# First layer: exponentials of two blocks in one instruction over a ring of 21 places without gaps; a chunk's maximum made right behind its last blocks' moves

## The chip, the cores and the metric
The kernel runs on 8 cores of one Trainium2 chip, one launch, with no exchange between cores. Each core computes half of one of four images. The metric is the device time of the slowest core in microseconds. A core has TensorE (PE, with its weight loads PEld), VectorE (DVE), ScalarE (ACT), GpSimd (POOL) and the DMA queues of SyncE (SP); each runs its own instruction stream, and semaphores order them.

## The reference
Two attention layers over x of 4 images, 256 channels and 64 x 64 places (hw = 4096). Layer 0 takes its softmax over the whole 4096 x 4096 matrix of an image, layer 1 over each row.
```python
# layer 0 (per image)
q, k, v = conv1x1(x, Wq, bq), conv1x1(x, Wk, bk), conv1x1(x, Wv, bv)   # 64 channels each
energy = einsum('bcn,bcm->bnm', q, k)
att = softmax(energy.reshape(b, hw * hw), axis=-1).reshape(b, hw, hw)
x = gamma * conv1x1(einsum('bcm,bmn->bcn', v, att), Wo, bo) + x
# layer 1: q, k of 32 channels, v of 256
attention = softmax(einsum('bdi,bdj->bij', q, k), axis=-1)
x = gamma * einsum('bcj,bij->bci', v, attention) + x
```

## The kernel before
Layer 0 is cut into 8 chunks of 512 columns of the energy matrix, and a chunk into 16 blocks of 128 x 1024 (two groups of 128 rows), 128 blocks in all. For a block:
- TensorE makes the energies: `energy0`, four products (L565) into two banks of PSUM.
- VectorE moves them to SBUF, into one of 21 places of a ring, and takes the lanes' maxima in the same instruction: `evacuate0` (L1189), with a separate accumulator read.
- ScalarE replaces them by their exponentials in place and sums them: `exp0` (L909, an ACTIVATE and an accumulator read). The bias is the chunk's negated maximum, the same for all of its blocks.
- The exponentials are split in a high part `phi`, rounded to fp32r (`round0`: ScalarE L917, VectorE L1245, GpSimd L1103), and a low part `plo`, the rest (VectorE L1261, GpSimd L1109). There are four slots of each, so a `round0` waits for the `attend0` of four blocks before.
- TensorE multiplies the values with both: `attend0`, four products (L584).

VectorE rounds blocks with i % 8 == 7, ScalarE the others (`hi_on`); GpSimd makes `plo` of even blocks, VectorE of odd ones (`lo_on_pool`), and GpSimd waits for VectorE's `plo` of the block before its own. From block 109 (`LAST`) on, ScalarE, GpSimd and VectorE take `phi` in turn, and VectorE all of `plo`.

The ring has 21 places, which lie scattered: eight where the second layer's values will be, eight in the tiles of x, four in `prob`, one over the weights. `AHEAD` is 19: in iteration i (even) VectorE moves blocks i + 19 and i + 20, into places whose blocks are through. TensorE in iteration i makes the energies of block i + 21, then attends block i. The three buffers of energies in PSUM let it be at most three blocks ahead of VectorE's moves.

The maximum of a chunk: behind the move of its last block VectorE reduces the 16 maxima per lane (lane_max, L1194); TensorE turns this column into a row in all lanes (`turn_max`, L575, two passes); VectorE reduces and negates it (`negate_max`, L1199), and ScalarE's first exponential of the chunk waits for that (`neg_set`). In iteration i with (i + 19) % 16 == 15 TensorE does `turn_max` ahead of `energy0(i + 21)`, and VectorE does `negate_max` at the end of iteration i + 1, behind its `plo`.

ScalarE in iteration i: exponential of block i + 1, `phi` of block i, and at i % 16 == 4 the move of the last chunk's product to SBUF (`move_out0`, L922, 512 columns). At the end of the layer it also moves projected columns (L929, 1024 columns). The order on each engine is the order of the program.
Of the kernel before, what the change touches and what calls it, by code (L numbers as in the profile page):

```python
# [30 lines left out]
P = 128  # L31
# [22 lines left out]
PLACES = ([(IN_VALUES, 0), (IN_VALUES, 1)] + [(IN_X, n) for n in range(NC)] + [(IN_PROB, s) for s in range(SLOTS)]  # L54
          + [(IN_VALUES, s) for s in range(2, VALUES_PLACES)] + [(IN_WEIGHTS, 0)])
# [10 lines left out]


# [32 lines left out]
def hi_on(i):  # L100

    if i < LAST:
        return ON_DVE if i % 8 == 7 else ON_ACT
    return (ON_ACT, ON_POOL, ON_DVE)[(i - LAST) % 3]
# [96 lines left out]
def build(nc, x, weights, wo0, percol, ident_d, out):  # L201
    ctx = ExitStack()
    with ctx:
# [6 lines left out]

        xs = sb("xs", [P, NC, CT, BANK], F32)

        qs = sb("qs", [P, N], F32R)
        ks = sb("ks", [P, N], F32R)
        prob = sb("prob", [P, SLOTS, WIDE], F32)
# [25 lines left out]
        with nc.sbuf_tensor("ring_weights", [P, WIDE], F32) as ring_weights:  # L241
            pass
        w0 = sb("w0", [P, 2, W0], F32R)
        w0_hi, w0_lo = w0[:, 0, :], w0[:, 1, :]
# [41 lines left out]
        with nc.sbuf_tensor("ring_values", [P, VALUES_PLACES, WIDE], F32) as ring_values:  # L286
            pass
        v_high = sb("v_high", [P, NT * C], F32R)
# [12 lines left out]
        def ring(i):  # L301

            kind, index = PLACES[i % RING]
            if kind == IN_VALUES:
                return ring_values[:, index, :]
            if kind == IN_X:
                return xs[:, index, :, :].rearrange("p k n -> p (k n)")
            return prob[:, index, :] if kind == IN_PROB else ring_weights[:, :]
# [41 lines left out]
        neg_set = sem("neg_set")  # L350
        s0_exp = sem("s0_exp")
# [64 lines left out]
        y_ready = sem("y_ready")  # L416

# [85 lines left out]
        def _(pe):  # L503
# [134 lines left out]
            for i in range(BLOCKS):  # L638
                if i + AHEAD < BLOCKS and (i + AHEAD) % U0 == U0 - 1:
                    turn_max((i + AHEAD) // U0)  # L640
                if i + E_AHEAD < BLOCKS:
                    energy0(i + E_AHEAD)
                if i in WO_AT:
                    project_out(WO_AT[i])
                if i == BLOCKS - 1:

                    pe.wait_ge(lanes_sum, 1)
                    pe.wait_ge(s0_out, NC - 1)
                    mm(ps[:, 0, 0:1], ones[:, 0:1].to_broadcast([P, P]), lane_sum[:, 0:1],
                       start=True, stop=True).then_inc(sum_full, 1)  # L650
                attend0(i)
# [206 lines left out]
        def _(act):  # L858
# [44 lines left out]

            def exp0(i):
                n, u = divmod(i, U0)
                if u == 0:

                    act.wait_ge(neg_set, n + 1)
                nc.scalar.activation(ring(i), ring(i), ACT.Exp, bias=neg_max[:, n:n + 1],  # L909
                                     accum_out=sums[:, i:i + 1]).then_inc(s0_exp, 1)  # L910

            def round0(i):
                act.wait_ge(s0_exp, i + 1)
                if i >= SLOTS:

                    act.wait_ge(s0_av, i - SLOTS + 1)
                nc.scalar.copy(phi[:, i % SLOTS, :], ring(i)).then_inc(hi_act, 1)  # L917
# [15 lines left out]
            exp0(1)  # L933
# [3 lines left out]
            for i in range(BLOCKS):  # L937
                if 1 <= i < BLOCKS - 1:
                    exp0(i + 1)
                if hi_on(i) == ON_ACT:  # L940
                    round0(i)
                if i % U0 == MOVE_AT and i > U0:
                    move_out0(i // U0 - 1)
                if i == SHARES_AT:

                    act.wait_ge(all_max, 1)
                    nc.scalar.activation(share[:], neg_max[:], ACT.Exp, bias=neg_all[:],
                                         scale=-1.0).then_inc(shares_set, 1)
                if i in WO_MOVE_AT:
                    move_wo(WO_MOVE_AT[i])  # L950
# [106 lines left out]
        def _(pool):  # L1057
# [38 lines left out]
            for i in range(BLOCKS):  # L1096
                if hi_on(i) == ON_POOL:
                    pool.wait_ge(s0_exp, i + 1)
                    if i >= SLOTS:

                        pool.wait_ge(s0_av, i - SLOTS + 1)
                    settled(pool)
                    nc.gpsimd.tensor_scalar(phi[:, i % SLOTS, :], ring(i), 1.0, 0.0,  # L1103
                                            ALU.mult, ALU.add).then_inc(hi_pool, 1)
# [47 lines left out]
        def _(dve):  # L1152
            nc.vector.memset(ones[:], 1.0).then_inc(consts_set, 1)

# [47 lines left out]
            def sum_exponentials():  # L1202

                dve.wait_ge(s0_exp, BLOCKS)
# [36 lines left out]
            def round0(i):  # L1241
                dve.wait_ge(s0_exp, i + 1)
                if i >= SLOTS:
                    dve.wait_ge(s0_av, i - SLOTS + 1)
                nc.vector.tensor_copy(phi[:, i % SLOTS, :], ring(i)).then_inc(hi_dve, 1)  # L1245

            for i in range(BLOCKS):
                if i % 2 == 0:

                    for ahead in (i + AHEAD, i + 1 + AHEAD):  # L1250
                        if ahead < BLOCKS:
                            evacuate0(ahead)
                if i == 2:
# [9 lines left out]
                last = i - 1 + AHEAD  # L1263
                if i % 2 and last < BLOCKS and last % U0 == U0 - 1:
                    negate_max(last // U0)
# [246 lines left out]
```

## Time and profile before
| | us |
|---|---|
| median of 3 runs | 616.75 (615.26 to 616.76) |
| profiled execution, its own time | 616.62 |
| its span, slowest core (core 5) | 614.8 |
| spans of the 8 cores | 610.6 to 614.8 |

| engine | busy us | share of the span |
|---|---|---|
| TensorE | 578.5 | 94% |
| VectorE | 496.7 | 81% |
| ScalarE | 490.1 | 80% |
| GpSimd | 279.3 | 45% |

A row of the timeline gives the start in us from the start of the span, the duration, the engine, the line, the operation, output and input, and in brackets the idle time of the engine before it with what ended it. The recorded duration of one instruction can reach over the start of the next on the same engine; the pitch from start to start is what it costs the engine. The recorded duration can also hold a wait.

### The profile page before, as it was taken

Reading aid. Unit: us, or ns where it says so; the run is one execution under the profiler, and the core shown is the slowest. Engines: PE = TensorE matmul, PEld = TensorE weight load, DVE = VectorE, ACT = ScalarE, POOL = GpSimd, SP = SyncE. Lnnn points to the kernel's source line nnn. Section 1 sums busy time; section 2 is a strip of 40 time slices with the busy share of each in tenths; the row PEclk is TensorE's granted clock in tenths of the full one; section 3 lists DMA queues with packets and bytes.
Section 4 is the critical chain, followed back from the end, with each engine's and each line's share of the span. In section 5 each row is a group of like instructions: output and inputs, shape, how many; then the busy total and the mean of one; then the engine's idle time right before and its main releaser. Section 6 shows DMA issues by size and latency. Waiting matters only on the chain.

```text
span 614.8 us, 7122 instructions; the slowest of 8 cores (610.6 to 614.8 us)
## 1 busy us (share of the span) xinstructions
PE 578.5 (94%) x2510; PEld 452.6 (74%) x2510; DVE 496.7 (81%) x626; ACT 490.1 (80%) x666; POOL 279.3 (45%) x126
## 2 busy tenths in 40 slices
PE   4998999999999999997999989999999999998996
PEld 3776777777777777774667877778788878886885
DVE  3898999999999999999888759886766778765334
ACT  4986999999999999999969435556788868884662
POOL 0862466656566665654349515966466500000000
PEclk9999999999999999999999979999999999998999
DMA  8200000000000000008000000000000002002000
GB/s 244 84 2 1 0 1 0 3 0 1 0 2 0 1 0 1 1 0 254 22 2 1 1 1 0 2 0 1 1 18 0 2 0 52 35 18 51 1 1 35
DMA packets 5494, 12.89 MB, mean 21 GB/s; under 512 B 1362, under 2 KB 1618, under 8 KB 5458
## 3 DMA queue, kind: packets, MB, share of 16 engines
q1 hardware_dynamic: 5458, 12.43, 7.1%
q8 instruction: 20, 0.33, 0.2%
q14 instruction: 16, 0.13, 0.1%
HBM read 10.29 MB, written 2.11 MB: 20 GB/s over the span
## 4 chain that ended last, share of the span: by engine, by line
PE 51%; ACT 30%; issue 9%; DVE 7%; POOL 2%; DMA 1%; SPq 0%; DVEq 0%; POOLq 0%
PE ps L759 28%; ACT phi L917 14%; ACT xs L909 6%; ACT ring_values L909 5%; PE ps L746 5%; PE ps L658 4%; PE ps L515 3%; ACT prob L909 3%; PE ps L711 3%; PE ps L565 2%; PE ps L584 2%; PE ps L604 2%; DMA xs<-x_in 1%; PE ps L667 1%; PE ps L693 1%
## 5 line engine op out<-in xcount | busy, mean ns | idle before, releaser
L1382 DVE TENSOR_TENSOR plo<-prob,phi 128x1024 fp32r<-128x1024 f32 x64 | 89.9, 1404 | 34.0 <-ACT prob L1038 34.0
L584 PE MATMUL ps<-phi,v_low 128*128 128x512 f32 x256 | 107.0, 418 | 10.9 <-POOL plo L1109 7.7
L1029 ACT ACTIVATE phi<-ps 128x1024 fp32r<-128x1024 f32 x64 | 65.7, 1027 | 63.8 <-PE ps L746 63.5
L565 PE MATMUL ps<-ks,qs 128*128 128x512 f32 x256 | 102.4, 400 | 0.9 <-DVE v_low L1163 0.8
L584 PE MATMUL ps<-plo,v_low 128*128 128x512 f32 x256 | 100.9, 394 | 0.0
L565 PE MATMUL ps<-v_low,qs 128*128 128x512 f32 x256 | 100.6, 393 | 0.0
L1149 POOL TENSOR_TENSOR att<-att,prob 128x1024 f32<-128x1024 f32 x30 | 74.0, 2467 | 39.8 <-DVE plo L1382 39.5
L1299 DVE TENSOR_REDUCE unit_neg<-ps 128x1 f32<-128x1024 f32 x48 | 58.7, 1223 | 37.8 <-PE ps L658 37.5
L584 PEld LDWEIGHTS ps<-phi,v_low 128*128 128x128 f32 x256 | 48.0, 188 | 36.3 <-POOL plo L1109 18.5
L759 PE MATMUL ps<-phi,v_low 128*128 128x512 f32 x256 | 70.2, 400 | 4.1 <-DVE att L1444 1.9
L1109 POOL TENSOR_TENSOR plo<-xs,phi 128x1024 fp32r<-128x1024 f32 x21 | 50.6, 2412 | 43.4 <-DVE plo L1261 27.5
L759 PE MATMUL ps<-phi,v_high 128*128 128x512 f32 x256 | 69.7, 396 | 0.0
L1038 ACT ACTIVATE prob<-ps 128x1024 f32<-128x1024 f32 x64 | 65.3, 1020 | 0.0
L1189 DVE TENSOR_SCALAR_CACHE_REDUCE ring_values<-ps 128x1024 f32<-128x1024 f32 x50 | 60.4, 1219 | 4.2 <-PE ps L565 3.4
L1109 POOL TENSOR_TENSOR plo<-ring_values,phi 128x1024 fp32r<-128x1024 f32 x20 | 48.3, 2415 | 31.5 <-DVE plo L1261 18.9
L759 PEld LDWEIGHTS ps<-phi,v_low 128*128 128x128 f32 x256 | 48.5, 191 | 16.6 <-ACT phi L1029 4.8
L1189 DVE TENSOR_SCALAR_CACHE_REDUCE xs<-ps 128x1024 f32<-128x1024 f32 x48 | 58.2, 1219 | 3.1 <-PE ps L565 2.4
L909 ACT ACTIVATE ring_values<-ring_values,neg_max 128x1024 f32<-128x1024 f32 x50 | 58.0, 1161 | 1.4 <-DVE neg_max L1199 1.4
L565 PEld LDWEIGHTS ps<-ks,qs 128*128 128x128 f32 x256 | 48.0, 187 | 14.3 <-DVE v_low L1163 1.6
L909 ACT ACTIVATE xs<-xs,neg_max 128x1024 f32<-128x1024 f32 x48 | 55.7, 1161 | 0.6 <-DVE neg_max L1199 0.6
L759 PEld LDWEIGHTS ps<-phi,v_high 128*128 128x128 f32 x256 | 48.0, 188 | 10.9
L565 PEld LDWEIGHTS ps<-v_low,qs 128*128 128x128 f32 x256 | 48.1, 188 | 10.7
(149 smaller groups left out, 1159.3 us busy)
## 6 DMA issues: line engine op xcount, KB each, us to landing
xs<-x_in SPq DMA_DIRECT2D x16, 512.0 KB, 5.3
y_out<-xs SPq DMA_DIRECT2D x8, 256.0 KB, 2.1
att<-z_dram SPq DMA_DIRECT2D x4, 256.0 KB, 4.6
att<-w_parts SPq DMA_DIRECT2D x1, 384.0 KB, 13.6
att<-w_parts SPq DMA_DIRECT2D x1, 256.0 KB, 5.7
wo0s<-w_o SPq DMA_DIRECT2D x1, 128.0 KB, 13.4
ident<-identity SPq DMA_DIRECT2D x1, 64.0 KB, 8.4
z_dram<-rzg SPq DMA_DIRECT2D x4, 2.0 KB, 3.9
```

Source lines behind the costliest of these rows:

```text
L565: last = mm(dst[:, j, :], qs[:, t * P:(t + 1) * P], k0[:, cols(n)], start=k0 is ks, stop=k0 is k0lo)
L584: last = mm(ps[:, n % 2, :], v0[:, 2 * u + j, :], part[:, i % SLOTS, j * BANK:(j + 1) * BANK], start=u == 0 and j == 0 and part is phi, st ...
L759: return mm(ps[:, 4 + k, :], v1(2 * u + j)[:, 0, lo, k * P:(k + 1) * P], part[:, u % SLOTS, j * BANK:(j + 1) * BANK], start=u == 0 and j = ...
L909: nc.scalar.activation(ring(i), ring(i), ACT.Exp, bias=neg_max[:, n:n + 1], accum_out=sums[:, i:i + 1]).then_inc(s0_exp, 1)
L917: nc.scalar.copy(phi[:, i % SLOTS, :], ring(i)).then_inc(hi_act, 1)
L1029: nc.scalar.activation(phi[:, u % SLOTS, :].rearrange("p (k n) -> p k n", k=2), banks, ACT.Exp).then_inc(s1_hi, 1)
L1038: nc.scalar.activation(prob[:, u % SLOTS, :].rearrange("p (k n) -> p k n", k=2), banks, ACT.Exp).then_inc(s1_prob, 1)
L1109: nc.gpsimd.tensor_tensor(plo[:, i % SLOTS, :], ring(i), phi[:, i % SLOTS, :].bitcast(F32), ALU.subtract).then_inc(lo_pool, 1)
L1149: nc.gpsimd.tensor_tensor(zacc(n), zacc(n), prob[:, u % SLOTS, :], ALU.add).then_inc(s1_sum, 1)
L1189: nc.vector.tensor_scalar(ring(i).rearrange("p (j n) -> p j n", j=2), energy_banks(i), 1.0, None, ALU.mult, ALU.max, accum_out=rmax[:, i:i ...
L1299: nc.vector.tensor_reduce(unit_neg[:, g // GROUP % 2, i, w:w + 1], ps[:, bank:bank + 2, :].rearrange("p k n -> p (k n)"), AX.X, ALU.max, n ...
L1382: nc.vector.tensor_tensor(plo[:, u % SLOTS, :], prob[:, u % SLOTS, :], phi[:, u % SLOTS, :].bitcast(F32), ALU.subtract).then_inc(s1_lo, 1)
```

## The change
- The 21 places become one tile `ring_places`, laid out over the weights, the second layer's upper values, x and `prob`, which now lie side by side; the ring goes through them in order of address from place 7, and `place(i)` gives a block's place.
- `EXPONENTIALS` lists the exponentials: two blocks (i even, i + 1) in one instruction of 2048 columns where their places are neighbours, else one by one. Their sum goes to the column of the first block; so VectorE clears `sums` at the start of the program, and waits on `s0_exp` use `exp_done(i)`, the number of the instruction.
- ScalarE issues the exponentials of blocks i + 2 and i + 3 in even iterations, ahead of `phi` of block i, or behind it where block i + 2 begins a chunk.
- ScalarE also takes `phi` of block 15 of each chunk; VectorE keeps block 7.
- TensorE does `turn_max` behind `energy0(i + 21)`; VectorE does `negate_max` right behind the moves of blocks i + 19 and i + 20, ahead of its `plo`.
```diff
-PLACES = ([(IN_VALUES, 0), (IN_VALUES, 1)] + [(IN_X, n) for n in range(NC)] + [(IN_PROB, s) for s in range(SLOTS)]
-          + [(IN_VALUES, s) for s in range(2, VALUES_PLACES)] + [(IN_WEIGHTS, 0)])
+PLACES = ([(IN_VALUES, 6), (IN_VALUES, 7)] + [(IN_X, n) for n in range(NC)] + [(IN_PROB, s) for s in range(SLOTS)]
+          + [(IN_WEIGHTS, 0)] + [(IN_VALUES, s) for s in range(6)])
...
+FIRST_PLACE = {IN_WEIGHTS: 0, IN_VALUES: 1, IN_X: 1 + VALUES_PLACES, IN_PROB: 1 + VALUES_PLACES + NC}
+def place(i):
+    kind, index = PLACES[i % RING]
+    return FIRST_PLACE[kind] + index
+EXPONENTIALS = []
+for first in range(0, BLOCKS, 2):
+    if place(first + 1) == place(first) + 1:
+        EXPONENTIALS.append((first, 2))
+    else:
+        EXPONENTIALS += [(first, 1), (first + 1, 1)]
...
-        return ON_DVE if i % 8 == 7 else ON_ACT
+        return ON_DVE if i % U0 == 7 else ON_ACT
...
+            return ring_places[:, place(i), :]
...
             for i in range(BLOCKS):
+                if i + E_AHEAD < BLOCKS:
+                    energy0(i + E_AHEAD)
                 if i + AHEAD < BLOCKS and (i + AHEAD) % U0 == U0 - 1:
                     turn_max((i + AHEAD) // U0)
-                if i + E_AHEAD < BLOCKS:
-                    energy0(i + E_AHEAD)
...
-                nc.scalar.activation(ring(i), ring(i), ACT.Exp, bias=neg_max[:, n:n + 1],
-                                     accum_out=sums[:, i:i + 1]).then_inc(s0_exp, 1)
+                for first, count in EXPONENTIALS:
+                    if first in (i, i + 1):
+                        both = ring_places[:, place(first):place(first) + count, :].rearrange("p s n -> p (s n)")
+                        nc.scalar.activation(both, both, ACT.Exp, bias=neg_max[:, n:n + 1],
+                                             accum_out=sums[:, first:first + 1]).then_inc(s0_exp, 1)
...
             exp0(0)
-            exp0(1)
             copy_turned(NC - 1)
...
             for i in range(BLOCKS):
-                if 1 <= i < BLOCKS - 1:
-                    exp0(i + 1)
+                if i % 2 == 0 and (i + 2) % U0:
+                    exp0(i + 2)
                 if hi_on(i) == ON_ACT:
                     round0(i)
+                if (i + 2) % U0 == 0 and i + 2 < BLOCKS:
+                    exp0(i + 2)
...
             nc.vector.memset(ones[:], 1.0).then_inc(consts_set, 1)
+            nc.vector.memset(sums[:], 0.0).then_inc(sums_cleared, 1)
...
                     for ahead in (i + AHEAD, i + 1 + AHEAD):
                         if ahead < BLOCKS:
                             evacuate0(ahead)
+                    if i + AHEAD < BLOCKS and (i + AHEAD) % U0 == U0 - 1:
+                        negate_max((i + AHEAD) // U0)
...
-                last = i - 1 + AHEAD
-                if i % 2 and last < BLOCKS and last % U0 == U0 - 1:
-                    negate_max(last // U0)
```

## Rows read from the trace of the kernel before

**Rows 1.** Page, part 1: busy us, share of the span, instructions of each engine
```profile
PE 578.5 (94%) x2510; PEld 452.6 (74%) x2510; DVE 496.7 (81%) x626; ACT 490.1 (80%) x666; POOL 279.3 (45%) x126
```
**Rows 2.** Windows, one chunk: length, busy us (instructions) per engine, clock, DMA, GB/s
```profile
120.80:152.70 31.90, 30.79 (x132) 23.88 (x131) 31.09 (x45) 31.90 (x49) 19.31 (x8) 1.00 0.00 1
```
**Rows 3.** Page, part 4: the chain that ended last, shares of the span by line
```profile
PE ps L759 28%; ACT phi L917 14%; ACT xs L909 6%; ACT ring_values L909 5%; PE ps L746 5%; PE ps L658 4%; PE ps L515 3%; ACT prob L909 3%; PE ps L711 3%; PE ps L565 2%; PE ps L584 2%; PE ps L604 2%; DMA xs<-x_in 1%; PE ps L667 1%; PE ps L693 1%
```
**Rows 4.** Timeline, GpSimd's subtraction and VectorE's next one
```profile
125.33 2.40 POOL L1109 TENSOR_TENSOR plo<-prob,phi 128x1024 fp32r<-128x1024 f32 x1 [1.89 <-DVE plo L1261]
127.46 1.35 DVE L1261 TENSOR_TENSOR plo<-prob,phi 128x1024 fp32r<-128x1024 f32 x1
```
**Rows 5.** Timeline: cast 0, exponential 16, the last neg_max, exponential 112
```profile
59.74 1.05 ACT L917 CAST phi<-ring_values 128x1024 fp32r<-128x1024 f32 x1
88.89 1.15 ACT L909 ACTIVATE ring_values<-ring_values,neg_max 128x1024 f32<-128x1024 f32 x1
279.71 0.28 DVE L1199 TENSOR_REDUCE neg_max<-ps 128x1 f32<-128x128 f32 x1
280.03 1.15 ACT L909 ACTIVATE xs<-xs,neg_max 128x1024 f32<-128x1024 f32 x1 [0.62 <-DVE neg_max L1199]
```
**Rows 6.** Timeline of ScalarE at a chunk's end: blocks 12 to 16 (part)
```profile
115.68 1.03 ACT L917 CAST phi<-xs 128x1024 fp32r<-128x1024 f32 x1
116.62 1.15 ACT L909 ACTIVATE xs<-xs,neg_max 128x1024 f32<-128x1024 f32 x1
117.67 0.18 ACT L909 ACTIVATION_READ_ACCUMULATOR xs<-xs,neg_max 128x1 f32 x1
117.77 1.03 ACT L917 CAST phi<-xs 128x1024 fp32r<-128x1024 f32 x1
...
119.85 1.03 ACT L917 CAST phi<-xs 128x1024 fp32r<-128x1024 f32 x1
120.79 1.15 ACT L909 ACTIVATE prob<-prob,neg_max 128x1024 f32<-128x1024 f32 x1
```
**Rows 7.** Timeline of ScalarE: moves of 512 and 1024 columns and what follows
```profile
132.32 0.58 ACT L922 COPY att<-ps 128x512 f32<-128x512 f32 x1
132.80 1.15 ACT L909 ACTIVATE ring_values<-ring_values,neg_max 128x1024 f32<-128x1024 f32 x1
...
292.61 1.01 ACT L929 COPY prob<-ps 128x1024 f32<-128x1024 f32 x1
293.51 1.15 ACT L909 ACTIVATE ring_values<-ring_values,neg_max 128x1024 f32<-128x1024 f32 x1
```
**Rows 8.** Timeline of VectorE at the same chunk's end: lane_max, `plo` 13, neg_max
```profile
117.88 0.17 DVE L1194 TENSOR_REDUCE lane_max<-rmax 128x1 f32<-128x16 f32 x1
...
119.21 1.22 DVE L1261 TENSOR_TENSOR plo<-xs,phi 128x1024 fp32r<-128x1024 f32 x1
120.34 0.28 DVE L1199 TENSOR_REDUCE neg_max<-ps 128x1 f32<-128x128 f32 x1
```
**Rows 9.** Timeline of TensorE there: start of `attend0(11)`, the transposition behind it
```profile
117.77 0.39 PE L584 MATMUL ps<-phi,v_low 128*128 128x512 f32 x1
...
118.69 0.38 PE L575 MATMUL ps<-ident,lane_max 128*128 128x128 f32 x2
```
**Rows 10.** Timeline: GpSimd behind ScalarE's cast, TensorE behind GpSimd
```profile
105.32 2.40 POOL L1109 TENSOR_TENSOR plo<-ring_values,phi 128x1024 fp32r<-128x1024 f32 x1 [2.23 <-ACT phi L917]
107.77 0.50 PE L584 MATMUL ps<-phi,v_low 128*128 128x512 f32 x1 [0.46 <-POOL plo L1109]
...
121.02 2.42 POOL L1109 TENSOR_TENSOR plo<-xs,phi 128x1024 fp32r<-128x1024 f32 x1 [1.76 <-ACT phi L917]
```
**Rows 11.** Timeline, end of the layer: cast 112, `attend0` of 112 and 114
```profile
282.31 1.03 ACT L917 CAST phi<-xs 128x1024 fp32r<-128x1024 f32 x1
...
285.85 0.50 PE L584 MATMUL ps<-phi,v_low 128*128 128x512 f32 x1 [0.78 <-DVE plo L1261]
...
289.56 0.50 PE L584 MATMUL ps<-phi,v_low 128*128 128x512 f32 x1 [1.38 <-DVE plo L1261]
```

More of the change, by code:

```diff
@@ L208, in sem @@
             return ctx.enter_context(nc.semaphore(name))
+        with nc.sbuf_tensor("ring_places", [P, RING, WIDE], F32) as ring_places:
+            pass
+        w0 = sb("w0", [P, 2, W0], F32R)
+        w0_hi, w0_lo = w0[:, 0, :], w0[:, 1, :]
+        v_high = sb("v_high", [P, NT * C], F32R)
         xs = sb("xs", [P, NC, CT, BANK], F32)
+        prob = sb("prob", [P, SLOTS, WIDE], F32)
         qs = sb("qs", [P, N], F32R)
         ks = sb("ks", [P, N], F32R)
-        prob = sb("prob", [P, SLOTS, WIDE], F32)
         phi = sb("phi", [P, SLOTS, WIDE], F32R)
@@ L238, in build @@
         w1raw = att[:, 2 * WIDE + W0:2 * WIDE + W0 + W1]
[L241 to L244, printed above, removed]
         w1_hi = sb("w1_hi", [P, W1], F32R)
@@ L284, in build @@
         k0lo = v_low[:, N:2 * N]
-        with nc.sbuf_tensor("ring_values", [P, VALUES_PLACES, WIDE], F32) as ring_values:
-            pass
-        v_high = sb("v_high", [P, NT * C], F32R)
         v1_halves = [v[:, :].rearrange("p (t h c) -> p t h c", t=NT // 2, h=2) for v in (v_low, v_high)]
@@ L301, in ring @@
         def ring(i):
[L303 to L308, printed above, removed]
+            return ring_places[:, place(i), :]
         ps = ctx.enter_context(nc.psum_tensor("ps", [P, 8, BANK], F32))
@@ L350, in build @@
         neg_set = sem("neg_set")
+        sums_cleared = sem("sums_cleared")
         s0_exp = sem("s0_exp")
@@ L416, in build, with exp_done @@
         y_ready = sem("y_ready")
+        def exp_done(i):
+            return s0_exp, next(k for k, (first, count) in enumerate(EXPONENTIALS) if first <= i < first + count) + 1
         def hi_done(i):
@@ L902, in _ @@
                     copy_turned(n)
+            act.wait_ge(sums_cleared, 1)
             def exp0(i):
@@ L908, in exp0 @@
                     act.wait_ge(neg_set, n + 1)
-                nc.scalar.activation(ring(i), ring(i), ACT.Exp, bias=neg_max[:, n:n + 1],
-                                     accum_out=sums[:, i:i + 1]).then_inc(s0_exp, 1)
+                for first, count in EXPONENTIALS:
[3 more added lines that the diff above has]
+                                             accum_out=sums[:, first:first + 1]).then_inc(s0_exp, 1)
             def round0(i):
-                act.wait_ge(s0_exp, i + 1)
+                act.wait_ge(*exp_done(i))
                 if i >= SLOTS:
@@ L1097, in _ @@
                 if hi_on(i) == ON_POOL:
-                    pool.wait_ge(s0_exp, i + 1)
+                    pool.wait_ge(*exp_done(i))
                     if i >= SLOTS:
@@ L1202, in sum_exponentials @@
             def sum_exponentials():
-                dve.wait_ge(s0_exp, BLOCKS)
+                dve.wait_ge(*exp_done(BLOCKS - 1))
                 nc.vector.tensor_reduce(chunk_sums[:], sums[:].rearrange("p (n u) -> p n u", u=U0), AX.X,
@@ L1241, in round0 @@
             def round0(i):
-                dve.wait_ge(s0_exp, i + 1)
+                dve.wait_ge(*exp_done(i))
                 if i >= SLOTS:
```

## The prediction
> **What bounds the kernel now.** Read the shares of the engines first [rows 1]: TensorE 94%, VectorE 81%, ScalarE 80%. That is a mean over two layers, so the second look is the busy time by stretch [rows 2]. In one chunk of the first layer (31.90 us, 16 blocks) ScalarE is busy for 31.90 us, without a gap, VectorE for 31.09 and TensorE for 30.79. The chain of waits agrees: it runs through ScalarE's casts (14%) and exponentials (6 + 5 + 3%) [rows 3]. So the body of the first layer is bound by ScalarE, but VectorE and TensorE stand within 4% of it. VectorE's figure holds waits: its `plo` subtraction lasts 1.35 us where GpSimd's is still running [rows 4] in place of 1.22 [rows 8], so I read that it can't start before GpSimd's is nearly through.
>
> Six periods from the exponential of block 16 (88.89) to that of block 112 (280.03) make 191.14 us, 31.86 each [rows 5]. The body by ScalarE's work: an exponential takes 1.14 us from start to start including its accumulator read, a cast 0.94 [rows 6], a move of 512 columns 0.48 [rows 7]. Sixteen, fourteen and one of these: 18.24 + 13.16 + 0.48 = 31.88. The terms are right.
>
> **Part 1, exponentials in pairs.** A single one holds ScalarE for 1.05 us until its accumulator read and 0.09 for that [rows 6]. The trace has no activation of 2048 columns. Two PSUM moves give the slope: 512 columns 0.48 us, 1024 columns 0.90 [rows 7], so 0.43 (0.42 to 0.44) per 512 and 0.86 per 1024 more. Pair: 1.05 + 0.86 + 0.09 = 2.00 us against 2.28, a gain of 0.28. The bounds are no gain (2.28, the cost simply doubling) and 0.86 replaced by a PSUM slope's lower end, 1.97; a whole cast for the second half would give 2.08. I take 2.00. Ring place i is (i+7) mod 21, and a pair beginning at an even i is split only where i mod 21 is 13: i = 34, 76, 118.
>
> The Trainium skill ("ScalarE: Activation LUTs", Rules for kernel authors) budgets about 0.3 us for each ACTIVATE plus 0.83 ns per element. By it a pair would be an estimated 2.00 us, and the row's single 1.14 agrees with its 1.15; were the page wrong by 0.08, the chain below would be 0.4 us longer per chunk.
>
> **Part 2, one VectorE cast in 16 blocks instead of two.** The cast of block 15 of a chunk moves to ScalarE: +0.94 there. ScalarE's work per chunk becomes 8 x 2.00 + 15 x 0.94 + 0.48 = 30.58, or 1.3 less than now. VectorE loses a cast of about 0.9.
>
> **Part 3, the maximum.** Number a chunk's blocks 0 to 15, with 16 the next chunk's first. The maximum of the next chunk is complete once block 31 of the ring is moved, in iteration 12. VectorE: move 31, lane_max, move 32, then (before) `plo` of 13, then neg_max [rows 8]. The change takes that `plo` (119.21 to 120.34, 1.13) out from in front of neg_max. On TensorE the transposition (L575) moves behind the four energy products of block 33, four times 0.23, so it comes 0.93 later [rows 9]. No wait is new, but ScalarE asks earlier. Before, exponential 16 is asked for 120.79 - 115.68 = 5.11 us after cast 12 starts; neg_max is ready at 120.34 + 0.28 = 120.62, only 0.17 before [rows 6, 8]. After, exponentials 14 and 15 stand ahead of cast 12, and behind it only casts 12, 13, 14: it is asked for 3 x 0.94 = 2.82 us after. The demand comes 2.3 us earlier and the answer hardly so: TensorE has finished `attend0(11)` at 118.69, and with four products, the transposition (0.38), 0.04 to react and neg_max (0.28) this is 120.32, 4.64 after cast 12 starts. ScalarE stands for about 1.9 us at each chunk's end, with cast 15 and everything after queued behind that wait. That is more than the 1.3 it gained. The 0.04 is from neg_max's end at 279.99 to the exponential at 280.03 [rows 5].
>
> Since VectorE, GpSimd and TensorE also shift against ScalarE, I follow the whole loop, from the start X of exponential (0,1) to that of the next chunk:
> 1. ScalarE to the start of cast 6: five pairs (0 to 9) 10.00, seven casts (15 of the chunk before, 0 to 5) 6.58, a move 0.48: 17.06.
> 2. Cast 6 takes 1.03, GpSimd starts 0.14 after it and takes 2.41, TensorE starts 0.05 after that [rows 4, 6, 10]: 3.63, so `attend0(6)` at 20.69.
> 3. From there TensorE has no gap: attend 6 to 11 and energies 28 to 33, 12 groups of four at 0.93 (from `attend0(11)` 117.77 to the transposition 118.69) [rows 9]: 11.15. Each input is earlier than its turn. GpSimd and VectorE alternate: GpSimd 2.41, VectorE from 0.13 before its end for 1.14, 0.08 to GpSimd. GpSimd ends `plo` 6 at 20.64, VectorE 7 (its cast 7 before it) at 21.65, GpSimd 8 at 24.14, VectorE 9 at 25.15, GpSimd 10 at 27.64, and TensorE comes to 8 and 10 at 24.41 and 28.12 only. So 31.84.
> 4. Transposition, reaction, neg_max, reaction: 0.38 + 0.04 + 0.28 + 0.04 = 0.74: 32.58.
> ScalarE alone would be there at 30.58, so the stall is 2.0 us. The period is 32.58 against 31.86, +0.72.
>
> **Start, end, sum.** Exponentials 2 and 3 go ahead of cast 0, from 59.74 [rows 5]: four pairs, six casts, no move, then steps 2 to 4: 59.74 + 8.00 + 5.64 + 3.63 + 11.15 + 0.74 = 88.90, where it is 88.89 now: nothing. Six periods of 32.58 are 195.48; the split pair at 34 lies on ScalarE's stretch (+0.28; that at 76 stands inside the stall), and in the last chunk there is no block 128, hence four products fewer (-0.93). Exponential 112 starts at 283.7 against 280.03: +3.7.
> Behind it cast 112 waits for two pairs instead of two singles: it ends 2.0 + 2.0 + 1.0 = 5.0 after it, now 3.3 [rows 11]. But TensorE takes up block 112 at 5.8 and waits again ahead of block 114, up to 9.5 us after exponential 112 [rows 11]; from there to the end of the layer its work is gapless. The later cast is mostly taken up there: VectorE's `plo` 112, 113, cast 114 and `plo` 114 end near 9.4. Between 0 and 1.2, I take 0.5. The clearing of the sums (one memset of 128 columns) lies before the first weights arrive: nothing, at most about 0.2, by lane_max's 0.17 [rows 8]. The second layer is untouched. Sum: 3.7 + 0.5 = +4.2 on the profiled execution's 616.62, 620.8 us; the median shown is 616.75, practically the same.
>
> The Trainium skill ("GPSIMD Engine Reference", Specifications) says that GpSimd's SBUF interfaces contend with VectorE instructions that have two SBUF inputs. The 1.35 us row agrees. Were it not so, `plo` 11 would come up to 0.1 us sooner, which TensorE's queue hides.
>
> **Rivals.**
> *TensorE runs ahead* (15%). If its slack lets the transposition be ready when VectorE is, neg_max follows move 32: 119.21 + 0.28, which is 3.81 after cast 12 starts, a stall of 1.0; period 31.6 (-0.26 five times), start -1.0, last period -0.8, splits +0.4, tail +0.5: -2.2, 614.4. For it: TensorE is the least busy of the three in a chunk [rows 2]. Against: the order of the queue puts attend 10, 11 and two energies ahead, and all of it is gapless.
> *The stall doesn't occur, ScalarE stays the bound* (15%): the point that decides is whether neg_max is set within 2.82 us of cast 12's start. Then the start gains 2.0, five periods 1.28 each less 0.56 for the splits, the last one 2.1, and the tail costs 0.5: -9.4, 607.2. For it: ScalarE has no gap today at all; against: the 0.17 of margin.
> *The pair gains nothing* (8%): 2.28 per pair puts 5 x 0.28 on each period, +1.4 x 6 more: about 628, half of it 624.5.
> The forecast, a loop closed by neg_max, has 62%. No way is seen by which the change would not do what it says: 61 of 64 pairs have neighbouring places.
>
> **Numbers.** 620.8 with its own range 618.5 to 623. To leave out no more than 2 in 10, from 613 (the first rival) to 625 (half of the third). A measurement tells 0.3%, 1.85 us, from nothing: faster 0.22 (the second rival and half of the first), same 0.13 (the rest of it and the edge of the forecast), slower 0.65.
>
> **What would show it.** Activations of 128x2048 at 1.97 to 2.05 us from start to start; ScalarE idle of 1.6 to 2.2 us ahead of the first exponential of chunks 1 to 6, released by neg_max, some 12 us in all, where now there is one of 0.62; VectorE waiting about 1 us for the transposition; TensorE gapless from block 6 to the transposition; a period of 32.6. Wrong if neg_max's releases are under 1 us, if the period is below 31.9, or if the pair costs over 2.1.

## The result, and the profile after
The changed kernel is slower: the ratio of its undisturbed executions to those of the kernel before is 1.0128, with a 95% interval of 1.0105 to 1.0151, some 7.9 us of 616; the two profiled executions differ by 624.25 - 616.62 = 7.6. Its median of four is 625.46 us against 616.0; one of the four (662.38), in which four cores show a granted clock of 0.85 to 0.87 in place of 0.99, counts in no comparison here or below. The others are 624.25, 624.9 and 626.02, and the middle one lies 8.9 above 616.0. The forecast was 620.8 and its own range 618.5 to 623: the direction and the wait for neg_max came as forecast, the measured time lies above that range, and the forecast +4.2 is about half of what was measured.

The page of the changed kernel, parts 1 and 4, against [rows 1, 3]:
```profile
PE 579.2 (93%) x2510; PEld 450.2 (72%) x2510; DVE 504.2 (81%) x621; ACT 479.9 (77%) x550; POOL 279.6 (45%) x126
PE 58%; DVE 25%; issue 9%; POOL 4%; ACT 1%; DMA 1%; SPq 0%; DVEq 0%; POOLq 0%; ACTq 0%
```
In the changed kernel ScalarE does 116 instructions fewer (61 pairs save an exponential and an accumulator read each, and six more casts are on it) and is busy 10.2 us less. But it is out of the chain: from 30% of the span in the kernel before to 1%. The chain now runs through TensorE and VectorE. One chunk by the windows (length, then busy us of PE, PEld, DVE, ACT, POOL), against [rows 2]:
```profile
156.40:189.70 33.30, 31.36 (x132) 23.74 (x131) 32.06 (x44) 30.82 (x33) 19.25 (x8) 1.00 0.00 1
```
33.3 us per chunk in place of 31.9, and ScalarE, gapless before, stands for 2.5 us of it. The waits of the body (us in total, times, longest) say for what:
```profile
PEld ps L600 <- POOL plo L1133: 28.1, 38, 1.7
ACT ring_places L931 <- DVE neg_max L1224: 13.3, 6, 2.2
PE ps L600 <- POOL plo L1133: 12.8, 24, 1.2
DVE neg_max L1224 <- PE ps L591: 4.5, 6, 0.8
```
Six times ScalarE waits 2.2 us for neg_max, six times VectorE waits for the transposition ahead of neg_max. The chunk's end on the timeline, ScalarE and then VectorE and TensorE, against [rows 6, 8, 9]. The first row holds casts 12 and 13, the second is cast 14:
```profile
150.85 1.99 ACT L939 CAST phi<-ring_places 128x1024 fp32r<-128x1024 f32 x2
153.08 1.06 ACT L939 CAST phi<-ring_places 128x1024 fp32r<-128x1024 f32 x1 [0.25 <-PE ps L600]
156.36 2.01 ACT L931 ACTIVATE ring_places<-ring_places,neg_max 128x2048 f32<-128x2048 f32 x1 [2.22 <-DVE neg_max L1224]
...
153.88 0.17 DVE L1219 TENSOR_REDUCE lane_max<-rmax 128x1 f32<-128x16 f32 x1
154.05 1.22 DVE L1214 TENSOR_SCALAR_CACHE_REDUCE ring_places<-ps 128x1024 f32<-128x1024 f32 x1
156.03 0.29 DVE L1224 TENSOR_REDUCE neg_max<-ps 128x1 f32<-128x128 f32 x1 [0.75 <-PE ps L591]
156.24 1.22 DVE L1288 TENSOR_TENSOR plo<-ring_places,phi 128x1024 fp32r<-128x1024 f32 x1
...
154.68 0.40 PE L581 MATMUL ps<-ks,qs 128*128 128x512 f32 x1
155.61 0.38 PE L591 MATMUL ps<-ident,lane_max 128*128 128x128 f32 x2
```
In order: lane_max is there at 154.05, the energies of block 33 start at 154.68 and the transposition only behind them at 155.61; VectorE has moved block 32 by 155.28 and stands 0.75 us; neg_max ends at 156.32 and ScalarE, whose cast 14 was done at 154.14, starts at 156.36.

### The profile page after: what moved, and what is told of

The parts are those of the page before. It is cut to its first block, busy times and chain, and to the rows that moved or that the text cites. A ratio compares the mean times of both kernels' runs of the same rounds, so it can differ in the third digit from the quotient of the medians.

```text
span 622.4 us, 7001 instructions; the slowest of 8 cores (618.9 to 622.4 us)
## 1 busy us (share of the span) xinstructions
PE 579.2 (93%) x2510; PEld 450.2 (72%) x2510; DVE 504.2 (81%) x621; ACT 479.9 (77%) x550; POOL 279.6 (45%) x126
## 4 chain that ended last, share of the span: by engine, by line
PE 58%; DVE 25%; issue 9%; POOL 4%; ACT 1%; DMA 1%; SPq 0%; DVEq 0%; POOLq 0%; ACTq 0%
PE ps L775 27%; DVE ring_places L1214 12%; PE ps L600 6%; PE ps L581 6%; DVE plo L1288 5%; PE ps L762 4%; PE ps L674 4%; PE ps L531 3%; POOL plo L1133 3%; PE ps L727 2%; DVE phi L1270 2%; PE ps L620 2%; DMA xs<-x_in 1%; PE ps L683 1%; PE ps L709 1%
## 5 line engine op out<-in xcount | busy, mean ns | idle before, releaser
L1133 POOL TENSOR_TENSOR plo<-ring_places,phi 128x1024 fp32r<-128x1024 f32 x54 | 130.1, 2409 | 104.9 <-ACT phi L939 61.3
L1214 DVE TENSOR_SCALAR_CACHE_REDUCE ring_places<-ps 128x1024 f32<-128x1024 f32 x128 | 154.7, 1219 | 7.3 <-PE ps L581 4.2
L931 ACT ACTIVATE ring_places<-ring_places,neg_max 128x2048 f32<-128x2048 f32 (+1 forms) x67 | 129.2, 1929 | 16.9 <-DVE neg_max L1224 16.9
L600 PE MATMUL ps<-phi,v_low 128*128 128x512 f32 x256 | 109.1, 426 | 17.2 <-POOL plo L1133 14.1
L939 ACT CAST phi<-ring_places 128x1024 fp32r<-128x1024 f32 x109 | 110.1, 1043 | 2.7 <-PE ps L600 2.7
L1288 DVE TENSOR_TENSOR plo<-ring_places,phi 128x1024 fp32r<-128x1024 f32 x74 | 105.2, 1431 | 3.2 <-POOL phi L1127 1.8
L775 PE MATMUL ps<-phi,v_low 128*128 128x512 f32 x256 | 70.6, 402 | 4.4 <-DVE att L1468 2.1
L600 PEld LDWEIGHTS ps<-plo,v_low 128*128 128x128 f32 x256 | 48.2, 188 | 9.5 <-issue 1.7
```

The lines of the kernel that those rows point to most:

```text
L600: last = mm(ps[:, n % 2, :], v0[:, 2 * u + j, :], part[:, i % SLOTS, j * BANK:(j + 1) * BANK], start=u == 0 and j == 0 and part is phi, st ...
L775: return mm(ps[:, 4 + k, :], v1(2 * u + j)[:, 0, lo, k * P:(k + 1) * P], part[:, u % SLOTS, j * BANK:(j + 1) * BANK], start=u == 0 and j = ...
L931: nc.scalar.activation(both, both, ACT.Exp, bias=neg_max[:, n:n + 1], accum_out=sums[:, first:first + 1]).then_inc(s0_exp, 1)
L1133: nc.gpsimd.tensor_tensor(plo[:, i % SLOTS, :], ring(i), phi[:, i % SLOTS, :].bitcast(F32), ALU.subtract).then_inc(lo_pool, 1)
L1214: nc.vector.tensor_scalar(ring(i).rearrange("p (j n) -> p j n", j=2), energy_banks(i), 1.0, None, ALU.mult, ALU.max, accum_out=rmax[:, i:i ...
L1288: nc.vector.tensor_tensor(plo[:, i % SLOTS, :], ring(i), phi[:, i % SLOTS, :].bitcast(F32), ALU.subtract).then_inc(lo_dve, 1)
```

## Experiments
The period is the time of one chunk. It is a mean of five, from the neg_max of block 16 (the second of the program) to that of block 96 (the seventh), so two split pairs are in it for kernels that pair. It is the sharper number: the total also holds the granted clock of the second layer, which differed between executions. It is read on the slowest core of the profiled execution. The ratio is to the kernel before as it ran beside each run.

| run | what differs | median us | ratio to before, 95% | period us |
|---|---|---|---|---|
| before | | 616.0 to 618.3 | 1 | 31.88 |
| changed | | 625.5 | 1.0128 (1.0105 to 1.0151) | 33.35 |
| e1 | before + part 3 | 616.4 | 0.9987 (0.9971 to 1.0002) | 31.90 |
| e2 | changed, part 3 undone | 629.2 | 1.0190 (1.0157 to 1.0223) | 34.06 (33.6 at clock 1.00, see below) |
| e3 | changed, transposition first | 621.2 | 1.0049 (1.0027 to 1.0070) | 32.51 |
| e4 | changed, no wait for neg_max | 611.0 | 0.9896 (0.9870 to 0.9923) | 31.03 |
| e5 | changed, cast 7 on ScalarE | 623.3 | 1.0096 (1.0067 to 1.0126) | 33.16 |
| e6 | changed, first exponentials behind cast 15 | 620.1 | 1.0031 (1.0010 to 1.0051) | 32.39 |
| e7 | e3 and e6 | 617.5 | 1.0002 (0.9984 to 1.0019) | 31.93 |
| e8 | maximum one iteration sooner, and e6 | 626.2 | 1.0141 (1.0115 to 1.0166) | 33.09 |
| e9 | e7, single exponentials in the last chunk | 617.5 | 0.9992 (0.9973 to 1.0012) | 31.93 |
| e10 | e3, VectorE casts 15 instead of 7, last chunk as e9 | 613.0 | 0.9927 (0.9901 to 0.9953) | 31.45 |
| e11 | changed, part 2 undone | 619.8 | 1.0031 (1.0011 to 1.0051) | 32.39 |

**Which part costs: e1 and e2.** The theory is that the pairs make ScalarE ask for the maximum earlier, the rival that the new place of the maximum costs by itself. e1 puts part 3 into the kernel before:
```diff
 (before.py, TensorE)
+                if i + E_AHEAD < BLOCKS:
+                    energy0(i + E_AHEAD)
                 if i + AHEAD < BLOCKS and (i + AHEAD) % U0 == U0 - 1:
                     turn_max((i + AHEAD) // U0)
-                if i + E_AHEAD < BLOCKS:
-                    energy0(i + E_AHEAD)
 (VectorE, behind the two moves; the three lines behind plo go)
+                    if i + AHEAD < BLOCKS and (i + AHEAD) % U0 == U0 - 1:
+                        negate_max((i + AHEAD) // U0)
```
Expected:

> The kernel before with part 3 alone: the transposition behind the energies of block i + 21, neg_max ahead of plo. Exponentials one by one, VectorE casts blocks 7 and 15 as before. Theory A (the loop closed by neg_max costs time only because the pairs make ScalarE ask 2.3 us earlier): here ScalarE still asks 5.11 us after cast 12, neg_max is there at about 4.6 to 4.7, no wait, period 31.9, total 616 to 617. Rival B (the new place itself costs: VectorE stands about 0.8 us for the transposition with its plo 13 behind it, and it has only about 0.8 us of slack per chunk): period 32.2 to 32.6, total 618 to 620.

Measured 0.9987 and a period of 31.90. VectorE waits 0.75 us for the transposition in each chunk here too, and it costs nothing. neg_max of e1 on the timeline:
```profile
119.62 0.29 DVE L1199 TENSOR_REDUCE neg_max<-ps 128x1 f32<-128x128 f32 x1 [0.75 <-PE ps L575]
151.54 0.29 DVE L1199 TENSOR_REDUCE neg_max<-ps 128x1 f32<-128x128 f32 x1 [0.75 <-PE ps L575]
```
In this kernel no exponential after the first waits for neg_max, so a wait on VectorE of the very same length that stands in the changed kernel is covered. The rival falls. e2 takes part 3 back from the changed kernel (the same lines the other way round):

> The changed kernel with part 3 taken back: transposition ahead of the energies, neg_max behind plo 13. Theory A: the pairs and the order of ScalarE cause the stall; neg_max now comes behind a plo 13 that waits for GpSimd's plo 12 to end, so the exponential of the next chunk starts about 0.3 us later than in the changed kernel, period 33.6, total 626 to 628. Rival B (the new place of the maximum is what costs): back to the time of before or under it, 608 to 616.

Measured 1.0190: slower still, against a rival that expected the time of before or less. ScalarE's waits there, one full and the last one:
```profile
191.89 2.01 ACT L931 ACTIVATE ring_places<-ring_places,neg_max 128x2048 f32<-128x2048 f32 x1 [2.53 <-DVE neg_max L1224]
...
293.67 2.00 ACT L931 ACTIVATE ring_places<-ring_places,neg_max 128x2048 f32<-128x2048 f32 x1 [4.01 <-DVE neg_max L1224]
```
The stall grew by the 0.3 expected, but the period by 0.7 and the last stall to 4.0. The other 0.4 of the period goes with TensorE's granted clock. On the slowest core it is 0.95 in every chunk, with some eight products 0.43 apart in place of 0.23 (the level of 1.2 GHz); in the changed kernel it is 1.00. Other cores of the same execution have chunks of both kinds. Two of core 0:
```profile
89.69:123.26 33.57, 31.12 (x132) 23.81 (x131) 32.10 (x44) 30.81 (x32) 19.26 (x8) 1.00 0.01 1
224.28:258.29 34.01, 32.04 (x132) 25.24 (x131) 30.71 (x45) 30.81 (x32) 19.24 (x8) 0.95 0.00 1
```
Without a split pair a chunk takes 33.6 us at 1.00 (33.6 was expected) and 34.0 at 0.95. So part 3 is worth 0.3 us per chunk to the changed kernel, and the rest of the difference between the totals is in part this clock. Why the clock fell here, and on the slowest core of no other kernel in these five periods, is open.

**What the stall costs in all: e4.** It leaves out the use of the chunk's maximum and takes a constant bias and a scale instead, so that the softmax is not the reference's; every instruction is still there. ScalarE waits only for the moves of the two blocks.
```diff
-                    act.wait_ge(neg_set, n + 1)
+                    act.wait_ge(consts_set, 1)
+                    act.wait_ge(s0_evac, max(i + 2, U0))
...
-   nc.scalar.activation(both, both, ACT.Exp, bias=neg_max[:, n:n + 1],
+   nc.scalar.activation(both, both, ACT.Exp, bias=ones[:, 0:1], scale=0.01,
```


> The changed kernel in which the exponentials don't use the chunk's maximum: a constant bias of 1 and a scale of 0.01, and ScalarE waits for the moves of the blocks alone instead of neg_max (the softmax is not the reference's; all instructions are there). It measures what the stall at the chunks' ends costs in all. Theory A: ScalarE is then the bound with 30.6 us per chunk, or VectorE and GpSimd in turn with up to 31.2; the span is 12 to 16 us under the changed kernel's, total 609 to 613. Rival C (the lag of VectorE and GpSimd behind their shared port bounds the chunk anyway): period over 32, total 618 or more.

Measured 611.0 us and a period of 31.0. ScalarE is then busy nearly throughout (window of one period):
```profile
89.00:120.00 31.00, 30.49 (x132) 24.09 (x131) 29.39 (x45) 30.74 (x33) 19.34 (x8) 1.00 0.01 2
```
The wait for neg_max is worth 2.3 us per chunk and 14 us in all (1.0128 - 0.9896 of 616). That is the prediction's second rival made real, and it shows what the change would have brought, had the maximum been in time: 6 us.

**The single links of the loop: e3, e6, e11, e5.** Each shortens one.
```diff
 e3 (TensorE)
+                if i + AHEAD < BLOCKS and (i + AHEAD) % U0 == U0 - 1:
+                    turn_max((i + AHEAD) // U0)
                 if i + E_AHEAD < BLOCKS:
                     energy0(i + E_AHEAD)
-                if i + AHEAD < BLOCKS and (i + AHEAD) % U0 == U0 - 1:
-                    turn_max((i + AHEAD) // U0)
```


> The changed kernel with only TensorE's order taken back: the transposition ahead of the energies of block 33, neg_max still ahead of plo 13. Theory A: VectorE's wait of 0.75 for the transposition goes, neg_max follows block 32's move at once; ScalarE's stall 2.22 becomes 1.4 to 1.5, period 32.5 to 32.6, total 620 to 621. Rival (TensorE's order is of no account, as ScalarE or VectorE bounds): 624 to 626.

```diff
 e6 (ScalarE)
-                if (i + 2) % U0 == 0 and i + 2 < BLOCKS:
-                    exp0(i + 2)
+                if (i + 1) % U0 == 0 and i + 1 < BLOCKS:
+                    exp0(i + 1)
```


> The changed kernel with the first exponentials of a chunk behind cast 15 of the chunk before instead of ahead of it. Theory A: ScalarE has 0.94 more to do before it asks for neg_max, and the loop from those exponentials round to the next is one cast shorter: stall 1.3 to 1.4, period 32.4, total 618.5 to 620.5. Rival (the stall is a fixed wait whatever stands ahead of it): 624 to 626.

```diff
 e11
-        return ON_DVE if i % U0 == 7 else ON_ACT
+        return ON_DVE if i % 8 == 7 else ON_ACT
```


> The changed kernel with part 2 undone: VectorE casts blocks 7 and 15, as before. Theory A: ScalarE's cast 15 stood inside the loop (it is queued behind the exponentials that wait for neg_max), so taking it out shortens the period by 0.94 to 32.4 (with the late last exponentials as in the changed kernel), total 619 to 621. Rival (VectorE's load binds): 33.3 or more, total 625 or more.

```diff
 e5
-        return ON_DVE if i % U0 == 7 else ON_ACT
+        return ON_ACT
```


> The changed kernel with the cast of block 7 on ScalarE too (VectorE has none before block 109). In the changed kernel that cast holds VectorE from 142.81 to 144.27, because it waits for GpSimd's plo 6 to end, and GpSimd's plo 8 then makes TensorE stand 0.32 ahead of block 8. Theory A: that delay of 0.5 to 0.6 goes from the loop, but plo 8 and 10 now wait for ScalarE's casts, which come 0.94 later: period 33.0 (32.7 to 33.1) against 33.3, total 622 to 624. Rival D (ScalarE's work counts, 0.94 more per chunk): period 34.2, total 630.

The periods came down by 0.84 (e3), 0.96 (e6), 0.96 (e11) and 0.19 (e5), where 0.8, 0.9, 0.9 and 0.3 were expected. The exponential of block 32 in e3, e6 and e11:
```profile
121.47 2.01 ACT L931 ACTIVATE ring_places<-ring_places,neg_max 128x2048 f32<-128x2048 f32 x1 [1.39 <-DVE neg_max L1224]
```
```profile
122.27 2.01 ACT L931 ACTIVATE ring_places<-ring_places,neg_max 128x2048 f32<-128x2048 f32 x1 [0.37 <-DVE neg_max L1224]
```
```profile
121.99 2.01 ACT L931 ACTIVATE ring_places<-ring_places,neg_max 128x2048 f32<-128x2048 f32 x1 [2.22 <-DVE neg_max L1224]
```
e6 and e11 are worth the same for the same reason, and the length of the stall does not show it: e6 puts cast 15 ahead of the waiting exponentials, e11 takes it off ScalarE, and either way it leaves the stretch between two answers of neg_max. In e6 the stall was to be 1.3 and is 0.37, because another 0.81 of the waiting now stands ahead of cast 15, which waits for TensorE:
```profile
120.85 1.05 ACT L939 CAST phi<-ring_places 128x1024 fp32r<-128x1024 f32 x1 [0.81 <-PE ps L600]
```
In e11 the stall is 2.22, as in the changed kernel, on a shorter loop. e5 takes away VectorE's cast 7 (see the section on the prediction) and gives ScalarE 0.94 us in a place where it waits anyway; the rival that counts ScalarE's work expected 34.2.

e1 and e11 also share out the loss. Each differs from the next by one part: before 31.88; with part 3 (e1) 31.90; with the ring and the pairs too (e11) 32.39; with part 2 too (the changed kernel) 33.35. So in this order part 3 costs nothing, the pairs 0.5 us per chunk, and the cast moved to ScalarE 1.0, two thirds of the loss.

**Two links at once: e7 (e3 and e6).**

> Both single edits together: transposition ahead of the energies of block 33, and a chunk's first exponentials behind cast 15. Theory A: the two shorten the same loop one after the other: period 33.30 - 0.85 - 0.94 = 31.5, stall about 0.5, just under the 31.86 of the kernel before; total 614 to 616.5. Rival (the gains overlap, as VectorE's move 32 ends late): period 32.0 or more, total 618 or more.

The total, 617.5 (1.0002), and the period, 31.93, lie between what was expected (614 to 616.5, 31.5) and the rival (618 or more, 32.0 or more). The stall of 0.5 expected is not there: no exponential of chunks 1 to 6 waits for neg_max, and behind e3 the second link has given 0.58 of 0.94. In its place ScalarE waits for TensorE ahead of cast 15:
```profile
120.09 1.06 ACT L939 CAST phi<-ring_places 128x1024 fp32r<-128x1024 f32 x1 [0.25 <-PE ps L600]
121.95 1.05 ACT L939 CAST phi<-ring_places 128x1024 fp32r<-128x1024 f32 x1 [0.80 <-PE ps L600]
122.91 2.00 ACT L931 ACTIVATE ring_places<-ring_places,neg_max 128x2048 f32<-128x2048 f32 x1
```
Cast 15 writes the `phi` slot of block 11, so `attend0(11)` must be done. With the wait for the maximum gone, the next limit is the four slots.

**The maximum sooner: e8.** VectorE moves block 31 in iteration 11 ahead of `plo` 11, TensorE turns it ahead of `attend0(11)`.
```diff
 (VectorE)
-                        if ahead < BLOCKS:
+                        if ahead < BLOCKS and ahead % U0 != U0 - 1:
                             evacuate0(ahead)
-                    if i + AHEAD < BLOCKS and (i + AHEAD) % U0 == U0 - 1:
-                        negate_max((i + AHEAD) // U0)
+                early = i + 1 + AHEAD
+                early = early if early < BLOCKS and early % U0 == U0 - 1 else None
+                if early is not None:
+                    evacuate0(early)
...
+                if early is not None:
+                    negate_max(early // U0)
...
 (TensorE, behind energy0; first exponentials of a chunk as in e6)
-                if i + AHEAD < BLOCKS and (i + AHEAD) % U0 == U0 - 1:
-                    turn_max((i + AHEAD) // U0)
+                if i + 1 + AHEAD < BLOCKS and (i + 1 + AHEAD) % U0 == U0 - 1:
+                    turn_max((i + 1 + AHEAD) // U0)
```


> The changed kernel with the maximum made sooner: VectorE moves a chunk's last block (31) one iteration earlier, ahead of plo 11, TensorE turns it ahead of attend0(11), VectorE makes neg_max behind plo 11 and then moves block 32; and the first exponentials stand behind cast 15. Theory A: neg_max is there before ScalarE asks, the loop is open and what was measured without the wait (period 31.0) comes back with the correct result: total 609 to 613, faster than both kernels. Rival (attend0(11) now waits for a later plo 11 and TensorE pays 0.5 to 1.1 per chunk): period 31.5 to 32, total 614 to 618.

The expectation missed, in the rival's direction and beyond it: 1.0141. neg_max is in time, and no exponential of chunks 1 to 6 waits for it. But the price was on the other side (a row each of VectorE, GpSimd, TensorE and ScalarE in e8):
```profile
153.28 1.22 DVE L1214 TENSOR_SCALAR_CACHE_REDUCE ring_places<-ps 128x1024 f32<-128x1024 f32 x1 [0.62 <-PE ps L581]
155.93 2.41 POOL L1133 TENSOR_TENSOR plo<-ring_places,phi 128x1024 fp32r<-128x1024 f32 x1 [3.23 <-DVE plo L1290]
155.91 0.50 PE L600 MATMUL ps<-phi,v_low 128*128 128x512 f32 x1 [0.65 <-DVE plo L1290]
157.18 1.05 ACT L939 CAST phi<-ring_places 128x1024 fp32r<-128x1024 f32 x1 [1.96 <-PE ps L600]
```
The move of block 31 has to wait 0.62 for its energies, `plo` 11 stands behind it, GpSimd's `plo` 12 waits 3.23 us for that, TensorE 0.65, and ScalarE's cast 15 1.96 for `attend0(11)`. An earlier maximum was paid for with later `plo`, on which all four engines hang.

**A version that beats both: e10**, and e9 to measure one of its edits alone.
```diff
 e10 against the changed kernel; e3's order on TensorE, and
-        return ON_DVE if i % U0 == 7 else ON_ACT
+        return ON_DVE if i % U0 == 15 else ON_ACT
 (exponentials; TAIL = BLOCKS - U0)
-    if place(first + 1) == place(first) + 1:
+    if place(first + 1) == place(first) + 1 and first < TAIL:
...
+                blocks = (i, i + 1) if i < TAIL else (i,)
...
-                    if first in (i, i + 1):
+                    if first in blocks:
 (ScalarE; from block 112 on as before the change)
-                if i % 2 == 0 and (i + 2) % U0:
+                if i % 2 == 0 and (i + 2) % U0 and i + 2 < TAIL:
                     exp0(i + 2)
+                if TAIL <= i + 1 < BLOCKS:
+                    exp0(i + 1)
...
-                if (i + 2) % U0 == 0 and i + 2 < BLOCKS:
+                if (i + 2) % U0 == 0 and i + 2 < TAIL:
                     exp0(i + 2)
```


> The kernel of run e7 with the exponentials of the last chunk (blocks 112 to 127) one by one and in the order of the kernel before. It measures what the pairs cost at the layer's end: there the changed kernel needs 34.1 us from exponential 112 to the scale of the layer (gscale), the kernel before 32.6. Theory A (cast 112 and the casts behind it come later by an exponential): 32.6 again, total 1.5 us under e7, 614 to 616. Rival (the end is bound by TensorE whatever the order): no change, 616 to 618.

> The changed kernel with transposition ahead of the energies, the last chunk's exponentials one by one, and VectorE casting block 15 of a chunk instead of block 7; the next chunk's first exponentials stay right behind cast 14. Theory A: the loop loses cast 15 (0.94) on ScalarE, the late transposition (0.85) and part of the pause before block 8 (0.3): period 31.2 to 31.4, ScalarE still waits 0.7 to 0.8 for neg_max; total 612 to 614.5, just faster than before. Rival (VectorE's cast behind neg_max delays plo 15 and the next chunk): period 31.9 or more, total 616 or more.

e9 gains nothing that can be measured: from exponential 112 to the scale of the layer it takes 34.08 us with single exponentials and e7 34.09 with pairs. So the theory on the layer's end falls (see the section on the prediction). e10 is 0.9927 (0.9901 to 0.9953) of the kernel before, 4.5 us faster. Its period is 31.45 (31.2 to 31.4 expected), its stall 0.61:
```profile
119.62 2.01 ACT L933 ACTIVATE ring_places<-ring_places,neg_max 128x2048 f32<-128x2048 f32 x1 [0.61 <-DVE neg_max L1228]
...
123.16 0.69 DVE L1274 CAST phi<-ring_places 128x1024 fp32r<-128x1024 f32 x1
```
VectorE's cast now stands where it has time and GpSimd is between two subtractions: 0.69 us, and no wait in it. No run changes that place alone: against e3, e10 has this cast and the last chunk's single exponentials, for which e9 shows no gain.

## Why the prediction was right or wrong
**Right.** The bound (ScalarE, with VectorE and TensorE close behind), the pair's price (predicted 2.00 from start to start; the rows below show 133.78 to 135.78), the stall (1.9 to 2.0 forecast, 2.22 measured), its cause (ScalarE asks before neg_max is there), VectorE's wait for the transposition (about 1 forecast, 0.75 measured), and steps 1 and 2 of the loop: in the chunk from 122.78, which has a split pair (0.28), cast 6 starts 17.36 after the start (17.06 + 0.28 forecast) and `attend0(6)` 21.00 (20.69 + 0.28).
```profile
122.78 2.01 ACT L931 ACTIVATE ring_places<-ring_places,neg_max 128x2048 f32<-128x2048 f32 x1 [2.22 <-DVE neg_max L1224]
...
133.78 2.00 ACT L931 ACTIVATE ring_places<-ring_places,neg_max 128x2048 f32<-128x2048 f32 x1
135.69 0.18 ACT L931 ACTIVATION_READ_ACCUMULATOR ring_places<-ring_places,neg_max 128x1 f32 x1
135.78 1.03 ACT L939 CAST phi<-ring_places 128x1024 fp32r<-128x1024 f32 x1
...
140.14 1.03 ACT L939 CAST phi<-ring_places 128x1024 fp32r<-128x1024 f32 x1
```
The two sides of the stall were each off. Counted from the start of cast 12, ScalarE asks at 154.14 - 150.85 = 3.29 us in place of 2.82, as cast 14 waits 0.25 for TensorE, and neg_max is there at 5.47 in place of 4.64. So the demand came 1.8 us earlier than before the change, not 2.3, and the answer later than forecast.

The Trainium skill's estimate ("ScalarE: Activation LUTs", Rules for kernel authors) of 2.00 us for the pair is what was measured.

**Wrong: step 3, "from there TensorE has no gap" (11.15 us).** It took 155.61 - 143.78 = 11.83, 0.68 more in each chunk. GpSimd, VectorE and TensorE between blocks 6 and 8:
```profile
141.31 2.41 POOL L1133 TENSOR_TENSOR plo<-ring_places,phi 128x1024 fp32r<-128x1024 f32 x1 [1.94 <-ACT phi L939]
145.61 2.41 POOL L1133 TENSOR_TENSOR plo<-ring_places,phi 128x1024 fp32r<-128x1024 f32 x1 [1.89 <-DVE plo L1288]
...
142.81 1.46 DVE L1270 CAST phi<-ring_places 128x1024 fp32r<-128x1024 f32 x1
144.31 1.23 DVE L1288 TENSOR_TENSOR plo<-ring_places,phi 128x1024 fp32r<-128x1024 f32 x1
...
143.78 0.50 PE L600 MATMUL ps<-phi,v_low 128*128 128x512 f32 x1 [0.39 <-POOL plo L1133]
148.07 0.51 PE L600 MATMUL ps<-phi,v_low 128*128 128x512 f32 x1 [0.32 <-POOL plo L1133]
```
The prediction put VectorE's cast 7 (about 0.9) under GpSimd's `plo` 6 and let only `plo` 7 wait for GpSimd's end. The cast waits as well: recorded at 142.81, it lasts 1.46, where it takes 0.69 alone (e10); GpSimd ends at 143.72. Then `plo` 7 and GpSimd's `plo` 8 come one behind the other, and TensorE reaches block 8 after 4.29 us in place of 3.72, 0.57 more. The rest of the 0.68 is the restart at block 8: the first product after a pause takes 0.34 or 0.35 to the next where others take 0.23. The 0.57 holds the same 0.11 for block 6, which the prediction left out too. In e5 and e10, which have no VectorE cast of block 7, TensorE reaches block 8 after 3.90 and 3.89 us; in e3 and e11, which keep it, after 4.30. In e5 the stretch from block 6 to the transposition is still 11.59, as `plo` 8 and 10 there wait for ScalarE's casts, so cast 7 explains 0.4 of the 0.57 by experiment, and the rest is read from the rows.
The Trainium skill ("GPSIMD Engine Reference", Specifications) names VectorE's two-port modes as well as its operations with two SBUF inputs as contending with GpSimd. The row agrees as far as the cast waited (1.46 us in place of 0.69); in which mode it ran, no run here shows. The prediction had used only the operations with two inputs.

Five periods at 0.7, the last at 0.2 (31.88 in place of 31.65) and the start (89.52 in place of 88.90) are the 4.4 us by which exponential 112 came later than forecast, 288.14 against 283.7.

**Wrong: the tail, "I take 0.5".** From exponential 112 to the layer's scale (gscale) the kernel before takes 312.61 - 280.03 = 32.58 us, the changed one 322.23 - 288.14 = 34.09, so 1.5. The argument there was the order of casts and pairs; e9 restores that order and nothing moves. The mistake was the point of reference. Part 3 takes `plo` 109 out from in front of the last neg_max, so exponential 112 starts earlier against GpSimd and VectorE, on which the end of the layer hangs: GpSimd's cast 110 starts 1.36 us before exponential 112 in the kernel before and 0.17 after it in the changed one.
```profile
288.31 2.03 POOL L1127 TENSOR_SCALAR phi<-ring_places 128x1024 fp32r<-128x1024 f32 x1
```
From that cast to gscale it is 33.94 us before (278.67 to 312.61) and 33.92 after. In the runs it is 33.78 to 33.95, whatever the order of ScalarE's work, except for e2 at 34.44. The lead of that cast over exponential 112 is 0.58 in e1, with part 3 alone, and 1.35 again in e2, with part 3 undone. Counted from the cast the tail costs nothing, and what looked like its price had been lost in the last chunk.

**The sum.** gscale comes 9.62 us later; 4.2 had been forecast. The span grew by 7.6 only: from gscale to the end it is 302.2 us before and 300.2 after. The two profiled slowest cores had different granted clocks there, 0.93 and 0.97 between 330 and 380 us, in work that the change does not touch:
```profile
330.00:380.00 50.00, 46.49 (x253) 39.53 (x252) 37.30 (x49) 26.50 (x30) 23.56 (x11) 0.93 0.00 1
```
```profile
330.00:380.00 50.00, 45.66 (x273) 39.16 (x271) 37.06 (x53) 30.31 (x36) 28.00 (x12) 0.97 0.00 1
```
(kernel before, then changed kernel). The other cores agree: in the kernel before, the two cores at 0.93 take 301.9 and 302.2 us from gscale to their end, the six at 0.97 298.5 to 299.5. So the totals understate what the first layer lost by about 2 us in this pair of executions.

**The rivals.** "TensorE runs ahead" is refuted by VectorE's 0.75 us in every chunk. "The pair gains nothing" is refuted by 2.00 us (its sum, 620.8 + 6 x 1.4, would be 629.2 and not about 628). "The stall doesn't occur" did not happen in the changed kernel, and e4, built to have no stall, shows two thirds of the gain forecast for it: 6.4 of 9.4 us (611.0 where 607.2 was forecast). Its period is 31.0 in the mean (with two split pairs, 0.11) and not 30.58; ScalarE's waits ahead of casts for TensorE, 1.0 us in five chunks, are another 0.2, and the last 0.1 is not traced.

## What to carry to other kernels
When work is merged on the bounding engine, look up when that engine asks for each value that it gets back from the others: a margin of 0.17 us says that the loop through that value is as tight as the engine itself, and grouping moves the question forward by the group's length. A cast that frees another engine can cost its whole length when it lands in that loop, as part 2 did. A loop is shortened by taking work out of the stretch between two of its answers (a cast behind the wait, products ahead of the transposition), wherever the time of waiting is seen: e6 and e11 gave the same 0.96 us with stalls of 0.37 and 2.22. Choose the point from which a tail is counted on the engine that ends it, not on the one that was changed.

## What the runs showed of the hardware
- VectorE's cast from SBUF to SBUF (0.69 us alone in e10, 1024 columns) waits for a running GpSimd subtraction nearly to its end, just as its two-input subtraction does; the wait is recorded in its duration, 1.46 us in the changed kernel.
- An activation of 2048 columns with its accumulator read takes 2.00 us from start to start, two of 1024 take 2.28 (2 x 1.14): 0.28 for one instruction and one read saved.
- TensorE's first product after a pause costs 0.11 us more than the next (0.34 against 0.23 to the following start, 143.78 to 144.12 in the changed kernel).
- In one execution of e2 some cores had a granted clock of 0.95 and others 1.00 in the same chunks; a chunk took 34.0 us at 0.95 and 33.6 at 1.00.
